# Linear attention with a mixture of experts: query products on VectorE, moments on GpSimd, a second output bank for the last sequence, first-layer weights in two loads

### What does this kernel compute?

```python
# x: (4, 2048, 256); Wq, Wk, Wv, Wo: (256, 256); Wg: (256, 8); W1: (8, 256, 512); W2: (8, 512, 256)
def attn(x, Wq, bq, Wk, bk, Wv, bv, Wo, bo):       # 16 heads of 16
    q = (x @ Wq.T + bq).reshape(Bx, Tx, H, D)
    k = (x @ Wk.T + bk).reshape(Bx, Tx, H, D)
    v = (x @ Wv.T + bv).reshape(Bx, Tx, H, D)
    q = jax.nn.elu(q) + 1.0
    k = jax.nn.elu(k) + 1.0
    kv = jnp.einsum('bthd,bthe->bhde', k, v)
    denom = jnp.einsum('bthd,bhd->bth', q, k.sum(axis=1))
    num = jnp.einsum('bthd,bhde->bthe', q, kv)
    out = num / jnp.clip(denom, 1e-06, None)[..., None]
    return out.reshape(Bx, Tx, Cx) @ Wo.T + bo

def ffn(x, Wg, W1, W2):                            # 8 experts, the best 2 of each token
    probs = jax.nn.softmax(xt @ Wg, axis=-1)
    topw, topi = jax.lax.top_k(probs, TOP_K)
    topw = topw / jnp.sum(topw, axis=-1, keepdims=True)
    combine = jnp.sum(jax.nn.one_hot(topi, E, dtype=xt.dtype) * topw[..., None], axis=1)
    h = jax.nn.relu(jnp.einsum('nd,edf->enf', xt, W1))
    y = jnp.einsum('enf,efd->end', h, W2)
    return jnp.einsum('ne,end->nd', combine, y)

xn = _layernorm(x, axis=-1)
return x + attn(xn, ...) + ffn(xn, ...)
```

### What does the change do?

Four things. The products of the queries with the key sums (weigh) and with the inverse denominators (scale) are made by VectorE for all 16 groups, where GpSimd made them for the first 12; the sum over each head now comes directly behind weigh, clipping and inversion directly ahead of scale. The moments (mean and variance from the statistics) go from VectorE to GpSimd, with the statistics in two buffers. For the four groups of the last sequence the second half of each output projection goes to PSUM bank ps_q, and waits no more for the addition of the first half. The first-layer weights of a block are stored and loaded as two halves by columns, each load waiting for the half of two blocks before to be used.

```diff
--- before.py
+++ after.py
...
-    w1_dram = nc.dram_tensor("w1_split", (E, P, HALVES, 2, F), F32, kind="Internal").ap()
+    w1_dram = nc.dram_tensor("w1_split", (E, FU, P, HALVES, 2, BLOCK), F32, kind="Internal").ap()
     pairs_dram = nc.dram_tensor("rows_by_expert", (E * REGION, ROW), F32, kind="Internal").ap()
...
         xt = sb(a, "xt", [P, 2, TILES, C])
-        stats = sb(a, "stats", [P, TILES, 6])
+        stats = sb(a, "stats", [P, 2, TILES, 6])
         msum = sb(a, "msum", [P, TILES])
...
         f = ExitStack()
-        w1b = sb(f, "w1b", [P, 2, HALVES, 2, F], F32R)
+        w1b = sb(f, "w1b", [P, 2, FU, HALVES, 2, BLOCK], F32R)
         xg = sb(f, "xg", [P, 2, SUB, ROW])
...
-        w1_in, xg_in = [sem("w1_in0"), sem("w1_in1")], [sem("xg_in0"), sem("xg_in1")]
+        w1_in, xg_in = [[sem(f"w1_in{k}{u}") for u in range(FU)] for k in range(2)], [sem("xg_in0"), sem("xg_in1")]
         xg_turned, xg_hi, xg_split = sem("xg_turned"), sem("xg_hi"), sem("xg_split")
...
             eng.wait_ge(ffn_split, CHUNKS)
-            eng.wait_ge(w1_stored, 16 * E * HALVES)
+            eng.wait_ge(w1_stored, 16 * E * HALVES * FU)
             eng.wait_ge(slots_ready, UNITS)
...
             return [w2s[:, i, e, first:first + FC // 2].rearrange("p a n -> p (a n)") for i in (HI, LO)]
...
+        def out_bank(g, pair):
+            if g >= GROUPS - GB and pair == 1:
+                return ps_q[:, :].rearrange("p (a c) -> p a c", c=C)
+            return ps_o[:, :, :]
...
             def store_w1(e, h):
                 sp.wait_ge(ffn_split, 4 * e + 2 * h + 1)
-                sp.dma_start(w1_dram[e][:, h], w1p[:, :, :].bitcast(F32)).then_inc(w1_stored, 16)
+                for u in range(FU):
+                    sp.dma_start(w1_dram[e, u][:, h], w1p[:, :, u * BLOCK:(u + 1) * BLOCK].bitcast(F32)).then_inc(w1_stored, 16)
...
-            def load_w1(b, k):
-                e = sp.value_load(expert_of[0:1, bass.ds(b, 1)], min_val=0, max_val=E - 1)
-                wait(sp, h_ready, FU * (b - 1))
-                sp.dma_start(w1b[:, k % 2].bitcast(F32), w1_dram[bass.ds(e, 1)].rearrange("a p h i f -> (a p) h i f")
-                             ).then_inc(w1_in[k % 2], 16)
+            def load_w1(b, k, u, e):
+                wait(sp, h_ready, FU * (b - 2) + u + 1)
+                sp.dma_start(w1b[:, k % 2, u].bitcast(F32), w1_dram[bass.ds(e, 1), u].rearrange("a p h i f -> (a p) h i f")
+                             ).then_inc(w1_in[k % 2][u], 16)
...
             def step(p, count, last):
                 for k in range(count):
-                    load_rows(STEP * p + k, k)
-                    load_w1(STEP * p + k, k)
+                    b = STEP * p + k
+                    e = sp.value_load(expert_of[0:1, bass.ds(b, 1)], min_val=0, max_val=E - 1)
+                    load_w1(b, k, 0, e)
+                    load_rows(b, k)
+                    load_w1(b, k, 1, e)
...
             def inverse_deviation(n):
                 k = n % 2
+                mean, spread = stats[:, k, :, 1::3], stats[:, k, :, 2::3]
+                pool.wait_ge(stats_ready, TILES * (n + 1))
+                pool.tensor_tensor(msum[:, :], mean[:, :, 0], mean[:, :, 1], ALU.add).then_inc(m_step, 1)
+                pool.tensor_tensor(mdiff[:, :], mean[:, :, 0], mean[:, :, 1], ALU.subtract).then_inc(m_step, 1)
+                pool.tensor_tensor(qsum[:, :], spread[:, :, 0], spread[:, :, 1], ALU.add).then_inc(m_step, 1)
+                pool.wait_ge(m_step, M_STEPS * n + 2)
+                pool.tensor_scalar(mdiff[:, :], mdiff[:, :], 0.5, None, ALU.mult).then_inc(m_step, 1)
+                pool.wait_ge(m_step, M_STEPS * n + 3)
+                pool.tensor_scalar(qsum[:, :], qsum[:, :], 1.0 / C, EPS, ALU.mult, ALU.add).then_inc(m_step, 1)
+                pool.tensor_scalar(minus_mean[:, k], msum[:, :], -0.5, None, ALU.mult).then_inc(mean_ready, 1)
+                pool.wait_ge(m_step, M_STEPS * (n + 1))
+                pool.tensor_tensor(msq[:, :], mdiff[:, :], mdiff[:, :], ALU.mult).then_inc(squared, 1)
+                pool.wait_ge(squared, n + 1)
+                pool.tensor_tensor(var_eps[:, :], msq[:, :], qsum[:, :], ALU.add).then_inc(var_ready, 1)
                 pool.wait_ge(var_ready, n + 1)
...
-            def weigh(g):
...
-                pool.wait_ge(q_ready, TILES * (g + 1))
-                pool.wait_ge(ksum_copied, g // GB + 1)
-                wait(pool, den_summed, g)
-                pool.tensor_tensor(weighed[:, :, :], qf[:, g % QRING], ksum[:, :].unsqueeze(1).to_broadcast([P, TILES, C]),
-                                   ALU.mult).then_inc(q_weighed, 1)
...
-            def scale(g):
...
-                pool.wait_ge(den_inverted, g + 1)
-                by_dim = qf[:, g % QRING].rearrange("p t (h d) -> p t h d", d=D)
-                pool.tensor_tensor(by_dim, by_dim, inv[:, :, :].unsqueeze(3).to_broadcast([P, TILES, HEADS, D]),
-                                   ALU.mult).then_inc(q_scaled, 1)
...
             def name_tokens(w):
...
                     inverse_deviation(at // TILES + 2)
-                g = attention(at, WEIGH)
-                if g is not None and g < GROUPS - GB:
-                    weigh(g)
-                g = attention(at, SCALE)
-                if g is not None and g < GROUPS - GB:
-                    scale(g)
                 w, u = unit(at)
...
                 if kind < HALVES:
-                    wait(act, w1_stored, 16 * (HALVES * e + kind))
+                    wait(act, w1_stored, 16 * FU * (HALVES * e + kind))
                 nc.scalar.copy(chunk_parts(c)[HI], wraw[:, c % 2]).then_inc(ffn_hi, 1)
             def normalize(n, first):
...
         def _(dve):
...
             def tile_stats(n, tiles):
                 dve.wait_ge(x_in[n % 2], 16 * (n // 2 + 1))
+                wait(dve, var_ready, n - 1)
                 for t in tiles:
-                    nc.vector.bn_stats(out=stats[:, t, :], in_=xt[:, n % 2, t, :]).then_inc(stats_ready, 1)
...
-            def moments(n):
...
-                slot = n % 2
-                dve.wait_ge(stats_ready, TILES * (n + 1))
-                nc.vector.tensor_tensor(msum[:, :], stats[:, :, 1], stats[:, :, 4], ALU.add).then_inc(m_step, 1)
-                nc.vector.tensor_tensor(mdiff[:, :], stats[:, :, 1], stats[:, :, 4], ALU.subtract).then_inc(m_step, 1)
-                nc.vector.tensor_tensor(qsum[:, :], stats[:, :, 2], stats[:, :, 5], ALU.add).then_inc(m_step, 1)
-                dve.wait_ge(m_step, M_STEPS * n + 2)
-                nc.vector.scalar_tensor_tensor(out=msq[:, :], in0=mdiff[:, :], scalar=0.25, in1=mdiff[:, :],
-                                               op0=ALU.mult, op1=ALU.mult).then_inc(m_step, 1)
-                dve.wait_ge(m_step, M_STEPS * n + 3)
-                nc.vector.tensor_scalar(qsum[:, :], qsum[:, :], 1.0 / C, EPS, ALU.mult, ALU.add).then_inc(m_step, 1)
-                wait(dve, shift_ready, n - 1)
-                nc.vector.tensor_scalar(minus_mean[:, slot], msum[:, :], -0.5, None, ALU.mult).then_inc(mean_ready, 1)
-                dve.wait_ge(m_step, M_STEPS * (n + 1))
-                wait(dve, rstd_ready, n)
-                nc.vector.tensor_tensor(var_eps[:, :], msq[:, :], qsum[:, :], ALU.add).then_inc(var_ready, 1)
+                    nc.vector.bn_stats(out=stats[:, n % 2, t, :], in_=xt[:, n % 2, t, :]).then_inc(stats_ready, 1)
...
-            def denominators(g):
-                dve.wait_ge(q_weighed, g + 1)
-                wait(dve, den_clipped, g)
-                nc.vector.tensor_reduce(out=den[:, :, :], in_=weighed[:, :, :].rearrange("p t (h d) -> p t h d", d=D),
-                                        axis=AX.X, op=ALU.add).then_inc(den_summed, 1)
-                dve.wait_ge(den_summed, g + 1)
-                nc.vector.tensor_scalar(den[:, :, :], den[:, :, :], DEN_MIN, None, ALU.max).then_inc(den_clipped, 1)
-                dve.wait_ge(den_clipped, g + 1)
-                wait(dve, q_scaled, g)
-                nc.vector.reciprocal(inv[:, :, :], den[:, :, :]).then_inc(den_inverted, 1)
...
-            def rest_of_q(g):
-                for h in range(HALVES):
-                    dve.wait_ge(q_hi, HALVES * g + h + 1)
-                    nc.vector.tensor_tensor(qs[:, LO, h], ps_t[:, h, :], qs[:, HI, h].bitcast(F32), ALU.subtract).then_inc(q_split, 1)
...
-            def add_attention(g, pair):
-                dve.wait_ge(xr_in[g % 2], 16 * (g // 2 + 1))
-                dve.wait_ge(o_ready, 2 * g + pair + 1)
-                part = xr[:, g % 2, 2 * pair:2 * pair + 2]
-                nc.vector.tensor_tensor(part, ps_o[:, :, :], part, ALU.add).then_inc(o_added, 1)
...
             def weigh(g):
...
                                         ALU.mult).then_inc(q_weighed, 1)
+                dve.wait_ge(q_weighed, g + 1)
+                wait(dve, den_inverted, g)
+                nc.vector.tensor_reduce(out=den[:, :, :], in_=weighed[:, :, :].rearrange("p t (h d) -> p t h d", d=D),
```

(87 more changed lines are left out.)

### What does the profiler show before the change?

One profiled execution on the slowest core, in us unless ns is written; L12 is line 12 of the kernel. 1 busy time (PEld: TensorE's weight loads), 2 busy tenths in 40 slices (PEclk: granted clock), 3 DMA queues, 4 the chain that ended last, 5 costly groups with the idle time before them and its releaser, 6 DMA issues.

```text
span 930.3 us, 18655 instructions
## 1 busy us (share of the span) xinstructions
PE 777.7 (84%) x5580; PEld 722.6 (78%) x5581; DVE 455.8 (49%) x1233; ACT 373.9 (40%) x858; POOL 441.5 (47%) x380
## 2 busy tenths in 40 slices
PE   2878568887888795577599999999999999999992
PEld 1767457676777583456499999999998999999992
DVE  4677386767676656654143343333433333333330
ACT  3776455344544440000044444434433433434440
POOL 3137767373657364700025364554535463544544
PEclk8999789798979887776599999999999999999997
DMA  4346435353535242422479899898989998998983
GB/s 150 122 150 202 151 127 197 117 184 115 201 120 187 90 172 69 147 82 91 149 243 259 257 254 253 228 258 232 255 251 227 261 256 224 264 254 228 268 203 40
DMA packets 65488, 175.31 MB, mean 188 GB/s; under 512 B 8994, under 2 KB 32548, under 8 KB 56356
## 3 DMA queue, kind: packets, MB, share of 16 engines
q1 hardware_dynamic: 31620, 128.68, 40.3%
q0 software_dynamic: 27168, 37.70, 21.5%
q10 hardware_dynamic: 6656, 8.39, 3.0%
HBM read 120.28 MB, written 54.46 MB: 188 GB/s over the span
## 4 chain that ended last, share of the span: by engine, by line
PE 54%; DMA 13%; DVE 12%; issue 7%; ACT 6%; POOL 4%; POOLq 1%; SPq 0%; ACTq 0%; DVEq 0%
PE ps_h L1079 17%; PE ps_y L1079 15%; DMA w1b<-w_split 8%; PE ps_o L1079 8%; DMA out<-ys,token_u 4%; POOL rows_by_expert L505 3%; PE ps_x L1235 3%; PE ps_q L1079 3%; PE ps_o L1175 2%; PE ps_g L1118 2%; ACT xa L571 2%; PE ps_k L1079 2%; DVE qs L877 2%; PE ps_t L1090 1%; DVE xr L883 1%
## 5 line engine op out<-in xcount | busy, mean ns | idle before, releaser
L542 POOL DMA_INDIRECT out<-ys,token_u x142 | 221.5, 1560 | 309.3 <-ACT ys L693 144.7
L1079 PE MATMUL ps_h<-xgs,w1b 128*128 128x256 f32 x1704 | 233.4, 286 | 13.0 <-DMA w1b<-w_split 11.1
L1079 PE MATMUL ps_y<-w2s,hts 128*128 x1704 | 227.1, 282 | 0.1
L1079 PEld LDWEIGHTS ps_h<-xgs,w1b 128*128 128x128 f32 x1704 | 212.0, 190 | 16.7 <-issue 10.1
L1079 PEld LDWEIGHTS ps_y<-w2s,hts 128*128 128x128 f32 x1704 | 213.5, 188 | 0.3 <-issue 0.3
L1055 DVE SCALAR_TENSOR_TENSOR hts<-ps_h,hts 128x512 fp32r<-128x512 f32 x142 | 98.2, 692 | 153.7 <-ACT hts L687 153.7
L505 POOL DMA_INDIRECT rows_by_expert<-xa,slot_u x124 | 123.4, 995 | 91.8 <-DVE slot_u L831 58.4
L687 ACT ACTIVATE hts<-ps_h 128x512 fp32r<-128x512 f32 x142 | 85.0, 598 | 118.3 <-PE ps_h L1079 118.3
L1079 PE MATMUL ps_k<-wkq,xns 128*128 128x264 f32 x384 | 69.7, 319 | 50.4 <-DVE kf L756 32.9
L1079 PEld LDWEIGHTS ps_k<-wkq,xns 128*128 128x128 f32 x384 | 56.2, 200 | 64.6 <-DVE kf L756 40.7
L1050 DVE TENSOR_TENSOR xgs<-ps_x,xgs 128x512 fp32r<-128x512 f32 x71 | 49.1, 692 | 86.2 <-ACT xgs L682 86.2
(11 more groups left out here) (152 smaller groups left out, 812.9 us busy)
## 6 DMA issues: line engine op xcount, KB each, us to landing
w1b<-w_split SPq DMA_DIRECT2D x71, 1024.0 KB, 6.7
xg<-rows_by_expert SPq DMA_DIRECT2D x71, 266.0 KB, 5.0
xt<-in_L_attn_x SPq DMA_DIRECT2D x16, 512.0 KB, 3.6
wraw<-in_L_ffn_W ACTq DMA_DIRECT2D x32, 256.0 KB, 3.7
w_split<-w1p SPq DMA_DIRECT2D x16, 512.0 KB, 3.5
xr<-in_L_attn_x SPq DMA_DIRECT2D x16, 512.0 KB, 4.4
out<-xr SPq DMA_DIRECT2D x16, 512.0 KB, 2.6
out<-ys,token_u POOLq DMA_INDIRECT x142, 5.7
```

The lines of the kernel that those rows point to most:

```text
L542: pool.indirect_dma_start(out_tokens, bass.IndirectOffsetOnAxis(ap=token_u[:, k, s:s + 1], axis=0), ys[:, k, s], None, compute_op=ALU.add) ...
L1079: ins = nc.tensor.matmul(out, stationary(s_), moving(m_), start=first and i == 0, stop=last and i == len(PASSES) - 1)
```

### How long did it take before?

| | |
|---|---|
| median of 3 runs | 933.17 us (932.57 to 935.87) |
| profiled execution | 932.0 us, span 930.3 us, mean granted clock 0.911 |
| TensorE busy | 777.7 us (84%), weight loads 722.6 |
| VectorE busy | 455.8 us (49%) |
| ScalarE busy | 373.9 us (40%) |
| GpSimd busy | 441.5 us (47%) |

### What was expected?

The order of work on VectorE was taken to set the pace up to 400 us, and TensorE to be full behind 480 us. 933 - 10 (VectorE) - 4 (bank) - 5 (loads) = 914 us, between 898 and 929.

### Faster or slower?

Run time went down by 2.7%.

The changed kernel takes 907.27 us (median of 4 runs, 905.84 to 908.26) against 932.87 us (927.03 to 935.87) for the kernel before beside it: ratio 0.9732, 95% interval 0.9682 to 0.9782. The kernel before was timed again beside the experiments, with medians of 929.30 and 929.85 us, so totals of different sets can differ by some 3.6 us without a reason in the kernel; where it matters the profiles are compared stage by stage. The profiled execution has a span of 904.8 us; VectorE is busy for 441.4 us (before 455.8), GpSimd for 421.3 (before 441.5).

What follows compares the result with a forecast made beforehand.

Steps and rivals of the forecast that it cites:

- Stalls of VectorE under GpSimd's products, put at 23 us: Small VectorE instructions last longer while GpSimd makes products: 13.5 us for comparisons, 5.5 for gden, 4 for masked products.
- VectorE 18 us lighter: VectorE gains 29 us of products but gives up 21 of moments, 3.5 of waiting and 23 of stalls.
- 10 us of the lighter VectorE on the path: Of some 18 us less on VectorE, TensorE hides part, so 10 us were booked as gain.
- 12 x 4.5 us of products leave it: net nothing: On GpSimd, moments add about 3 us of latency in early sends, but products leave: no net change.
- 3 were put down: GpSimd's moments were to add about 3 us of latency in the early chain of sends.
- Second bank, 4 us: In four groups the wait between a projection's halves, 0.94 us each, goes: about 4 us gained.
- Loads, 5 us of the 11.2 waited: Last stage: first-half weights load earlier; TensorE waits 8.2 us there and 3.0 at its start, 5 booked.
- The way to the other side, smaller pieces and slower transfers: Halved load pieces slow transfers, every block waits for weights: 21 us more, ending at 940 us; slower had chance 0.06.

### Why was the prediction right, and which of its steps were not?

The prediction was 914 us, from 10 us on VectorE, nothing on GpSimd, 4 for the bank and 5 for the loads. The kernel went from 932.87 to 907.27 us. The main cause is that GpSimd no longer makes the large query products. With these products on GpSimd again the kernel takes 918.7 us, with them on VectorE 905.5, when the sum over heads is made in the slot of scale in both (the kernel before took 929.3 and 929.9 us beside them). The last key, VectorE's last kf instruction, starts at 344.3 us in the one and at 335.4 in the other, and the profiles are 11.3 us apart.

- **Stalls of VectorE under GpSimd's products, put at 23 us, and VectorE 18 us lighter: right.** The comparison chosen went from 1066 to 224 ns (16 times), gden from 837 to 183 (8 times), the masked product from 1479 to 424 (4 times): 13.5 + 5.2 + 4.2 = 22.9 us. Of the 18 us, 3.5 were waiting; the other 15 stand against 14.4 us by which VectorE's busy time fell, although it makes twelve pairs of products more. That GpSimd's products cost time even where nothing needs their result was shown by 16 idle ones: the last key came 10.9 us later and the kernel took 915.2 us, and a product of VectorE with 1.23 us lasted 3.67 beside one of them. In that run GpSimd's own sends were delayed too, so not every us of the 10.9 need be a stall. The Trainium skill, "SBUF — State Buffer", section "Who interferes with whom", has the rule: a VectorE instruction with two inputs in SBUF contends with a GpSimd instruction that reads SBUF. The trace agrees as far as it goes: the instruction that reads qf and inv was held, while the sum with its one input kept 1220 ns. But gden, with a single input, was held as well, 4.35 us once beside two products in the kernel before, so the count of inputs alone does not tell. The same section says that the one issued first holds the other; in the record of this run it looks otherwise: the VectorE instruction has the earlier start, 247.79 against 248.46, and was the one that lasted longer, and here the measurement decides, with the caution that times of GpSimd in a trace are rough.
- **10 us of the lighter VectorE on the path: about right; a second gain was in no term.** The last key came 16.4 us earlier. From the kernel before, 2.5 us are gained when everything is changed but the products on GpSimd and the place of the sum, 8.9 more with the products on VectorE: 11.4 against the 10 booked. The other 5.0 come when the sum over heads stands directly behind weigh and not at the slot of scale. The prediction had no term for that.
- **GpSimd, "12 x 4.5 us of products leave it: net nothing": wrong.** The moments cost where no product had stood. The 28 sends of the first unit, at 60 to 105 us, come before the first weigh; each set of moments takes 1.8 us more between two of them, and ScalarE waits for them to land. The kf instruction of tile 20 comes at 109.7 us instead of 104.6, 5.1 us later where 3 were put down. With the moments back on VectorE it comes at 104.2, the last key 6.3 us earlier than in the changed kernel, and the kernel takes 898.4 us; its profile is 8.4 us shorter. An engine's total, 54 us less, said nothing of a chain that runs before the relief. What leaving does for VectorE depends on the rest: with the products on GpSimd the moments there still bring the last key forward by the 2.5 us, with the products on VectorE they set it back by the 6.3.
- **Second bank, 4 us: the term was right, and a step was missing beside it.** It removes four waits of 0.94 us, 3.8 us. With one bank instead of two the last four groups, from the first product of ps_o for group 12 to the last projection, take 49.6 us, with two 45.3. Of these 4.3 us, 3.3 are idle time of TensorE and the rest its products, at a granted clock of 0.50 instead of 0.58 of full speed. But the groups took 44.3 before, so nothing arrived. The sum over heads now stands ahead of the remaining part of q, which frees the projection: ahead of the first projections of the four groups TensorE waits 10.9 us in all instead of 7.5, and 6.4 with the sum put behind. The measured cases are: one bank 44.3 (sum behind) and 49.6 (ahead); two banks 38.8 behind (39.8 with the products on GpSimd) and ahead 45.3, with three more kernels at 43.2, 43.6 and 43.9. The order thus goes with 4.4 to 6.5 us, about what the bank gives. Only 1.6 to 3.1 us of that are idle time of TensorE. The rest is longer products at a lower granted clock (0.50 to 0.63 with the sum ahead, 0.62 to 0.65 behind), and whether the order causes the lower clock stays open. In the whole kernel the order cancels out: the sum behind costs 5.0 us by the last key, gives back 6.5 in the last four groups, and the total is 905.5 against 907.3 us.
- **Loads, 5 us of the 11.2 waited: the size was right or a little low.** The last stage, from the first product of ps_h to the last of ps_y, shrank by 8.2 us. With the whole load back, and the rows ahead of it again as before, it is 5.0 us longer, at 449.3. Of the other 3.2 us against the 452.5 of before, 2.5 are less waiting for the same weights (5.7 us against 8.2), for a reason that stays open; five kernels with two early half loads lie between 443.1 and 445.8, so a part may be their spread. Whether the earlier issue or the halving does it stays open too: holding both halves back also held the rows back, and the kernel took 1014.1 us.
- **The way to the other side, smaller pieces and slower transfers:** it did not come. TensorE no longer waits for these weights behind 460 us, only 2.6 us for the rows.

The total came out 7 us below the forecast: the first stage gave 16.4 us against 10 and the last 8.2 against 5, while the bank's 4 us did not arrive. That it came so near is in part luck. The loss of 5 us in the sends and the gain of 5.0 us by the place of the sum were both missed in size, and they cancel.

### What carries over to other kernels?

When an engine pair stalls each other, read the stall from the same instruction in calm and busy places (224 against 1066 ns) and book it beside the work that moves. Ask of work that moves to a less busy engine when it stands there, not how much leaves that engine in all: eight instructions of 0.2 us between sends cost 5.5 us by the twentieth tile, and moved back they gave the best kernel here, 898.4 us. When an instruction is put ahead of others on its engine, look at what stands right behind it and who waits for that: a sum of 1.22 us, once a group, gained 5.0 us by the last key and went with a loss of 6.5 in the last four groups. And when an edit undoes two things at once, undo one of them alone beside it: with the products and the sum put back together the last key came 13.9 us later, and 5.0 of them were the place of the sum.

### What was not expected of the hardware?

An idle product on GpSimd can lengthen a VectorE instruction by more than its own time: 3.67 instead of 1.23 us, 2.44 more, beside a product recorded with 1.91. And two half loads that wait as one whole load did made the last stage 557.3 us long instead of 449.3, with 84.7 us of TensorE's waits in 61 pieces on rows that stood behind them on the queue.
